# Look-up of experts: gathers and sums in groups of 64 rows instead of 32, two slots, ten tables, and the look-ups' products in PSUM

### Which function is being tuned?

```python
h = (x @ W_in.T).reshape(B, T, H, HD)                      # H = 8 heads, HD = 32
top_a_s, top_a_i = top_k(einsum('bthd,hsd->bths', h, keys_a), 16)
top_b_s, top_b_i = top_k(einsum('bthd,hsd->bths', h, keys_b), 16)
prod_s = top_a_s[..., :, None] + top_b_s[..., None, :]
prod_i = top_a_i[..., :, None] * 128 + top_b_i[..., None, :]
top_scores, top_pos = top_k(prod_s.flat, 16)
idx = take_along_axis(prod_i.flat, top_pos)
w = softmax(top_scores)
out = sigmoid(h @ u) * sum_k w[k] * expert_v[idx[k]]       # 16 rows of 32 floats
out = layer_norm(out @ W_out.T) * ln_w + ln_b
```

### What was edited?

Groups of 4 heads and 64 gathers, so two groups a tile; two slots of 64 rows instead of three of 32; ten tables in the rings instead of twelve; the five steps of the sum are spread over the 64 gathers. `p_hot` goes, and `look_up` runs twice over half of the places, with its intermediate values in banks 5 and 6 of PSUM, which no other instruction of that stage uses.

```diff
-SLOTS = 3
-HG = 2
+SLOTS = 2
+HG = 4
 RG = HG * KP
 GPT = HP // HG
-RING = 12
-STEPS = (5, 10, 14, 18, 22)
+RING = 10
+STEPS = (6, 18, 30, 42, 52)
...
-        hot = sb("p_hot", [P, HP * KP, KP])
...
             def look_up(value, place, bounds, steps):
 
-                link(dve.tensor_tensor(hot[:, :, :], place.unsqueeze(2).broadcast_to([P, HP * KP, KP]),
-                                       bounds[:, :].unsqueeze(1).broadcast_to([P, HP * KP, KP]), ALU.is_ge))
-                hv = hot[:, :, :].rearrange("p (h k) r -> p h k r", k=KP)
-                link(dve.tensor_tensor(hv, hv, steps.unsqueeze(2).broadcast_to([P, HP, KP, KP]), ALU.mult))
-                link(dve.tensor_reduce(value, hot[:, :, :], AX.X, ALU.add))
+                n = HP * KP // 2
+                hot = ps[:, 5:7, :].rearrange("p a n -> p (a n)").rearrange("p (n r) -> p n r", r=KP)
+                hv = hot.rearrange("p (h k) r -> p h k r", k=KP)
+                for i in range(2):
+                    link(dve.tensor_tensor(hot, place[:, n * i:n * i + n].unsqueeze(2).broadcast_to([P, n, KP]),
+                                           bounds[:, :].unsqueeze(1).broadcast_to([P, n, KP]), ALU.is_ge))
+                    link(dve.tensor_tensor(hv, hv, steps[:, HP // 2 * i:HP // 2 * (i + 1), :].unsqueeze(2)
+                                           .broadcast_to([P, HP // 2, KP, KP]), ALU.mult))
+                    link(dve.tensor_reduce(value[:, n * i:n * i + n], hot, AX.X, ALU.add))
```

### What does the profiler show before the change?

One profiled execution on the slowest core, in us unless ns is written; L12 is line 12 of the kernel. 1 busy time (PEld: TensorE's weight loads), 2 busy tenths in 40 slices (PEclk: granted clock), 3 DMA queues, 4 the chain that ended last, 5 costly groups with the idle time before them and its releaser, 6 DMA issues.

```text
span 13420.0 us, 91880 instructions
## 1 busy us (share of the span) xinstructions
PE 4883.6 (36%) x25608; PEld 2502.7 (19%) x25608; DVE 6201.2 (46%) x21896; ACT 2406.9 (18%) x3237; POOL 9438.6 (70%) x9512
## 2 busy tenths in 40 slices
PE   7788157714810477114800476114800000100000
PEld 3343124302400142002400242002400000100000
DVE  4546875576692345166591345176591000371000
ACT  3234022401400134001400134001400000000000
POOL 0000577787788777787787777787787777887777
PEclk8788577856855688556855688556855555555555
DMA  2101022101100212002100211002000000000000
GB/s 40 32 15 21 10 43 38 23 16 33 25 13 13 46 25 33 16 16 38 22 11 13 46 27 30 16 16 42 17 11 13 16 12 12 15 16 13 12 12 14
DMA packets 439130, 296.42 MB, mean 22 GB/s; under 512 B 190700, under 2 KB 400044, under 8 KB 438380
## 3 DMA queue, kind: packets, MB, share of 16 engines
q1 hardware_dynamic: 175032, 154.61, 6.7%
q0 software_dynamic: 262144, 134.74, 5.9%
q10 hardware_dynamic: 1440, 1.18, 0.0%
HBM read 204.96 MB, written 6.72 MB: 16 GB/s over the span
## 4 chain that ended last, share of the span: by engine, by line
POOL 66%; issue 17%; DMA 7%; PE 6%; DVE 3%; ACT 1%; SPq 0%; ACTq 0%; POOLq 0%; DVEq 0%
POOL got L178 56%; DMA got<-in_L_ffn_expert_v,expert 7%; POOL got L207 5%; POOL got L201 4%; PE ps L1387 1%; PE ps L1370 1%; PE ps L1335 1%; POOL merged L215 1%; DVE a_part L1489 1%; PE ps L471 0%; PE ps L584 0%; PE ps L596 0%; ACT a_ex L1436 0%; PE ps L747 0%; PE ps L343 0%
## 5 line engine op out<-in xcount | busy, mean ns | idle before, releaser
L178 POOL DMA_INDIRECT got<-in_L_ffn_expert_v,expert x8192 | 8144.5, 994 | 3910.7 <-issue 2239.4
L1781 DVE BATCH_NORM_STATS2 p_stats<-p_proj 128x6 f32<-128x256 f32 x64 | 22.1, 413 | 4396.0 <-ACT p_proj L1772 4396.0
L1754 PE MATMUL ps<-ident,merged 128*128 128x128 f32 x128 | 40.3, 426 | 5357.9 <-POOL merged L215 4345.4
L1489 DVE TENSOR_REDUCE a_part<-ps 128x1 f32<-128x512 f32 (+3 forms) x2304 | 1365.4, 640 | 301.2 <-PE ps L1335 294.8
L1436 ACT ACTIVATE a_ex<-ps 128x1024 f32<-128x1024 f32 (+2 forms) x1408 | 1317.8, 964 | 888.4 <-PE ps L1370 624.0
L1335 PE MATMUL ps<-a_ka,a_qa 96*128 96x512 bf16 (+11 forms) x3584 | 1000.9, 363 | 283.4 <-DMA a_ka<-a_parts 128.8
L1754 PEld LDWEIGHTS ps<-ident,merged 128*128 128x128 f32 x128 | 21.2, 206 | 5381.9 <-POOL merged L215 3981.2
L1370 PE MATMUL ps<-a_qa,a_ka 99*128 99x512 bf16 (+12 forms) x3584 | 859.5, 332 | 33.9 <-DMA a_qa<-a_mt 21.9
L1765 ACT ACTIVATE p_mT<-ps 128x256 f32<-128x256 f32 x64 | 24.5, 383 | 4449.7 <-PE ps L1754 4449.0
L1387 PE MATMUL ps<-a_ex,a_va 128*32 128x512 f32 (+3 forms) x5632 | 718.7, 583 | 59.6 <-ACT a_ex L1436 59.1
L207 POOL TENSOR_TENSOR got<-got 128x512 f32<-128x512 f32 (+2 forms) x768 | 685.5, 893 | 15.9
(11 more groups left out here) (318 smaller groups left out, 9920.6 us busy)
## 6 DMA issues: line engine op xcount, KB each, us to landing
got<-in_L_ffn_expert_v,expert POOLq DMA_INDIRECT x8192
a_qa<-a_parts SPq DMA_DIRECT2D x288, 128.0 KB, 6.6
a_ka<-a_parts SPq DMA_DIRECT2D x288, 128.0 KB, 8.0
e_w<-in_L_ffn_W SPq DMA_DIRECT2D x64, 128.0 KB
e_w<-in_L_ffn_W SPq DMA_DIRECT2D x8, 1024.0 KB
p_wi<-in_L_ffn_W_inT SPq DMA_DIRECT2D x12, 256.0 KB
p_wo<-in_L_ffn_W_outT SPq DMA_DIRECT2D x12, 256.0 KB
x<-in_L_attn_x SPq DMA_DIRECT2D x2, 1024.0 KB
```

Of the source, the lines that this page charges most:

```text
L178: pool.indirect_dma_start(self.got[slot][:, j, :], None, self.a["L3_ffn_expert_v"], bass.IndirectOffsetOnAxis(self.expert[:, i, col:col + ...
L1489: dve.tensor_reduce(dst, bank, AX.X, ALU.max).then_inc(s["freed"], 1)
```

### How fast was the old version?

| | us |
|---|---|
| median of 3 runs | 13452.07 (13429.94 to 13453.8) |
| the profiled execution's own time | 13421.9 |
| its span | 13420.0 |
| POOL busy | 9438.6 (70%) |
| DVE busy | 6201.2 (46%) |
| PE busy | 4883.6 (36%) |
| ACT busy | 2406.9 (18%) |

### Did it help?

New time over old: 0.9747, so faster.

The changed kernel takes 13,106.6 us in the median of 4 runs (13,097.3 to 13,121.8) beside 13,452.9 of the kernel before: a ratio of 0.9747, 95% interval 0.973 to 0.9764, 346 us less. Forecast were 13,142 and 13,060 to 13,230. On a second chip the ratio was 0.9733 (0.9719 to 0.9747). The profiled execution took 13,100.4, its span is 13,098.5.

What follows compares the result with a forecast made beforehand. POOL's never-dry queue of gathers and sums was taken as the bound. Groups -60, look-ups -251 and DVE's own time +1 make 310 less than the median 13,452: 13,142 us, range 13,060 to 13,230.

Steps and rivals of the forecast that it cites:

- What bounds the kernel: POOL's queue of gathers and sums never runs dry; time is its start, plus that queue, plus a tail of some 26 us.
- floor, stretches and landing waits: POOL's queue of 11,958 us: undisturbed groups 11,300, gathers and adds lengthened beside DVE work 462, waits for landing gathers some 183.
- Groups of 64: POOL's sums: per 64 rows, ten sum instructions become five of twice the size; 60 us less, 35 at the upper bound.
- Products in PSUM: DVE's look-ups, halved, product reading its first input from PSUM: their cost to POOL falls from 346 to 95, gaining 251 us.
- what stays: Holds of gathers by look-ups after the change: 79 us worked out, 151 at random phase, 95 taken.
- rows 6: Profile rows before the change: line 672's DVE add, one input in PSUM, lets a gather inside it pass at 0.94 us.
- the rival in which the product still holds: In look-ups, PSUM takes only one product operand away; four holds of 0.60 in each of 126 look-ups, 13,349 us; chance 0.06.
- Two SBUF inputs: Skill's rule: a DVE instruction with two SBUF inputs contends with POOL's SBUF reads; with at most one, not unless two-port.
- Two slots, ten tables, later sums: Slot waits on POOL, table waits on DVE and a last sum 41 us later were each forecast to cost 0.
- Slower rival: POOL runs dry at a layer's four turns; dry for 100 us at each, the time is 13,542 us; chance 0.03.

Runs made afterwards that it cites:

- the groups alone: Kernel before with only 64 gathers a group, two slots, ten tables and the new sum steps; look_up as before in SBUF: 13,358.5 us, ratio 0.9945.
- the run with the steps in PSUM: Kernel before with the new groups, look_up at full size, and its tensor rise moved to PSUM bank 7: 13,218.1 us, ratio 0.9841.
- the kernel that has those four holds: Changed kernel with the look-up halves' intermediate values in an SBUF tensor of 128x1024 instead of PSUM: 13,094.9 us, ratio 0.9747.

### Why was the prediction right, and where it was off?

*What bounds the kernel.* Right: the page's split of POOL's queue into floor, stretches and landing waits carried the whole forecast, and in every run but that with four tables the queue was never dry.

*Groups of 64.* 60 us forecast, 75 (51 to 95) alone. The sizes were right to the hundredth: 3.65 forecast for the multiplication and 3.652 counted as its median, 2.36 for the add and 2.356 as its median. That 60 came out is partly luck. The forecast let a sum hide 0.10 of idle time, having taken 0.30 for the gap of 0.305; the traces of the kernel before and of the groups alone make it 0.12. So the sums' own parts bring 46, not 60, and what fills the gap is a fall of the stretches by 31, which the forecast had at nothing.

*Products in PSUM.* 251 forecast, 293 alone. The 346 before is borne out: of the 462 us of stretches, 286 on gathers and 68 on sums end with a look-up's compare or product, 354 in all. The term that was mis-sized is what stays, 95 taken, 52 to 57 counted. I had moved it up from the worked-out 79 for phases undone by sums in between, and reality lay below even that. The error lies in the first compare of a look-up: 0.60 each by forecast, 0.25 and 0.26 counted in the changed kernel's two traces. It does not nearly always catch a gather. In a tile's first look-up it catches one in 42 and 38 of 63 cases, in the second in 12 and 18. A look-up of six instructions of 1.265 keeps step with gathers of 1.25 for its whole length, so one that begins in the gap stays in it: of the second look-ups that met no sum, 40 of 52 and 37 of 56 cost nothing at all. Averaging over a random first phase does not know this. The second compare was understood: where no sum fell beside the pair it costs 0.03 in first look-ups, as forecast, and where one did, 0.50 to 0.63.

*The reason given for it* was half wrong, though it hardly touched the number. The text let the product hold nothing "by rows 6". That is true, and at full size it is worth 137 us (the run with the steps in PSUM). At half size the product costs next to nothing even with both inputs in SBUF (6 us counted on gathers in that run). So that the sum came out with the product at nothing does not show that PSUM was the reason. For the same cause the rival in which the product still holds was wrongly priced: it put 0.60 on each of four holds, 13,349, and the kernel that has those four holds is within 20 us of the changed kernel.

*Two SBUF inputs.* The Trainium skill's rule on them ("SBUF — State Buffer", § Who interferes with whom) stood for the look-ups in every run: with two, a gather that needed its indices meanwhile was held; with one, none was, whether beside 1.23 or 2.29 us. The inference of the Trainium skill in the same section that a tensor_tensor leaves descriptor generation alone does not carry over to an indirect gather: 2.75 us instead of 0.94 beside the compare.

*Two slots, ten tables, later sums.* 0 each, and right: a ratio of 0.9999 with two slots, no loss even with six tables, and leads of 182 to 187 us at the turns (205 forecast, from 256, which was not quite the smallest: tile 40 had 252).

*Slower rival.* Its price per turn was about right, its number of turns was not: three, not four.

### What carries over to other kernels?

Where DVE runs beside gathers on POOL, ask of each DVE instruction whether it has two inputs in SBUF, and put one of them in PSUM, even a table of 16 numbers: with the larger groups and no halves, that beat the whole change. If it can't be moved, cut it so that each piece is just shorter than the period of what it would hold (1.23 against 1.25 us here) and chains in the same rhythm; uneven pieces lost more here, and smaller ones gained nothing. And when busy time of inserted instructions falls by 191 us, look at what they had been hiding before booking it.

### What was not expected of the hardware?

The hold of a two-input DVE instruction costs a gather the time by which it outlasts the gather's need for its indices: a second compare of 0.97 us cost 0.31 to 0.33 in 102 meetings, and one of 1.23 us that started 0.10 after a gather cost 0. In the first trace every gather took 2 to 3 ns longer (median 947 against 944 or 945 in the others), some 20 us in the sum over 8192, with no change in the program; what sets it stays open.
